# Cross-attention and experts in one block, with the first expert's weights and row buffers prepared in the last routing step

### Which function is being tuned?

```python
def reference(x, ctx, Wq, bq, Wk, bk, Wv, bv, Wo, bo, Wg, W1, b1, W2, b2):
    # attention, head width 16
    n = layernorm(x)
    q, k, v = heads(n @ Wq + bq), heads(ctx @ Wk + bk), heads(ctx @ Wv + bv)
    x = x + merge(softmax(q @ k.T / 4) @ v) @ Wo + bo
    # experts, E = 8, K = 2
    xf = layernorm(x).reshape(4096, 256)
    topv, topi = top_k(softmax(xf @ Wg), 2)
    gates = topv / sum(topv)
    cap = ceil(4096 * 2 / 8 * 1.05)            # 1076 rows for each expert
    pos = place of each (token, choice) in its expert, in token order
    keep = pos < cap
    rows of each expert, gathered: h = gelu(rows @ W1 + b1); y = h @ W2 + b2
    return x + sum over both choices of (gate * keep * y)
```

### What was edited?

The two blocks become one. The experts' function now makes its buffers before the main block and returns its parts, which the attention's engine programs call:

- The buffers of the attention's first stages are allocated in a scope that ends before the experts' buffers are made; the buffers of the context stage and the late buffers lie on the right side of memory. The late buffers can now lie over the context buffers from which keys are still being stored, so SyncE (before the load of `xr`) and VectorE (before the first reciprocal) wait at step 1 until those stores have landed.
- The first expert's raw weights are loaded at step 7 instead of 8. ScalarE makes their high parts at the end of step 7. VectorE makes the low parts in step 8, the first behind the reciprocal, the second behind the table's sum.
- `xin` is cleared by GpSimd in step 8, instead of by VectorE after the attention.
- The list of slots of the first expert, `near`, is written by VectorE directly, ahead of `slots`, and GpSimd starts the gathers on it.

```diff
+        def keys_kept(eng):
+            eng.wait_ge(cs["diag"], 16 * (B - 1))
+            eng.wait_ge(cs["kept"], 16 * 24)
+            eng.wait_ge(cs["kept_low"], 16 * 12)
...
 sync_step:
             if f_on:
                 sp.wait_ge(s["x1_ready"], after(SUB * j))
+                if k == 1:
+                    keys_kept(sp)
                 sp.dma_start(xr[:], xv[j]).then_inc(s["xr_loaded"], 16)
-            if not b_on and f_on:
+            if k == NCH - 1:
                 sp.dma_start(whole["w1raw"][:], w1[0]).then_inc(whole["s_w"], 16)
                 sp.dma_start(whole["w2raw"][:], w2[0]).then_inc(whole["s_w"], 16)
...
 act_step:
             if b_on:
                 act_group(act, k, NG - 1)
+            if k == NCH - 1:
+                ffn["high"](act)
...
 dve_step:
             if f_on:
                 dve.wait_ge(s["dt_ready"], after(NG * (j + 1)))
+                if k == 1:
+                    keys_kept(dve)
                 dve.wait_ge(s["rb_psum"], after(2 * j))
                 dve.reciprocal(rd[:], dt[:]).then_inc(s["rd_ready"], 1)
+            if k == NCH:
+                ffn["low"](dve, 1)
...
                 add_table(dve, j)
+                if k == NCH:
+                    ffn["low"](dve, 3)
                 choose(dve, j)
...
 finish_table:
+            dve.scalar_tensor_tensor(out=ffn["near"][0][:], in0=token[:, 0:ETILES], scalar=-1.0,
+                                     in1=empty[:, 0:ETILES], op0=ALU.add, op1=ALU.add)\
+               .then_inc(whole["e"]["near_ready"], 1)
             dve.scalar_tensor_tensor(out=whole["slots"][:], in0=token[:], scalar=-1.0, in1=empty[:],
...
 pool_step:
                                    ALU.add).then_inc(s["xr_bias"], 1)
+                if k == NCH:
+                    ffn["clear"](pool)
                 variance_root(pool, j, mv2, ve2, rs2, "x2")
...
         @block.gpsimd
         def _(pool):
             steps(pool, pool_step)
+            pool.wait_ge(s["x1_stored"], after(16 * NCH))
+            ffn["gpsimd"](pool)
...
 experts:
+    def high_first(act):
         act.wait_ge(s_w, after(32))
         act.activation(w1h[0][:], w1raw[:], ACT.Copy).then_inc(s["w_high"], 1)
         act.activation(w2h[0][:], w2raw[:], ACT.Copy).then_inc(s["w_high"], 1)
...
-    @block.vector
-    def _(dve):
-        for one in xin:
-            dve.memset(one[:], 0.0).then_inc(s["x_clear"], 1)
-        for part in (1, 3):
-            split_weights(dve, 0, 0, part)
+    def low_first(dve, part):
+        split_weights(dve, 0, 0, part)
+
+    def vector_experts(dve):
         rest_x(dve, 0, 0, 0)
...
-    @block.gpsimd
-    def _(pool):
-        pool.wait_ge(whole["s"]["slots_ready"], after(1))
+    def clear_rows(pool):
+        for one in xin:
+            pool.memset(one[:], 0.0).then_inc(s["x_clear"], 1)
+
+    def gpsimd_experts(pool):
         for u in range(2):
             pool.wait_ge(whole["row_stored"][u], after(16 * NCH // 2))
         for c in range(NX):
             pool.wait_ge(added[c], 16)
-        nearby(pool, 0, 0)
         for c in range(2):
             pool.wait_ge(s["x_clear"], after(c + 1))
             gather(pool, 0, 0, c)
+        pool.wait_ge(whole["s"]["slots_ready"], after(1))
         pairs(pool, pool_pair)
```

More of the change, by code:

```diff
@@ L158, in build, with attention_and_experts @@
         banks = [top.enter_context(nc.psum_tensor(f"bank{i}", [P, 512], F32)) for i in range(8)]
[L159 to L167, removed]
+        attention_and_experts(nc, top, whole, passed, banks, rows,
+                              x, ctxT, watt, wg, bcols, brows, w1, b1, w2, b2, cst, out)
+def attention_and_experts(nc, ctx, whole, passed, banks, rows,
+                          x, ctxT, watt, wg, bcols, brows, w1, b1, w2, b2, cst, out):
     sb = lambda name, shape, dt: ctx.enter_context(nc.sbuf_tensor(name, shape, dt))
@@ L172, in attention_and_routing @@
     ident = cc[:, C_ID:C_ID + P]
-    wq = sb("wq", [P, KC, D], F32)
     wo = sb("wo", [P, KC, D], F32)
@@ L181, in attention_and_routing @@
     ones = sb("ones", [P, P], BF16)
-    kst = sb("kst", [KROWS, NT, TW], F32R)
-    vst = sb("vst", [TW, NT, P], F32)
-    vf = sb("vf", [S, B, D], F32)
     k_tiles = nc.dram_tensor("k_tiles", (B, P, NT, TW), F32, kind="Internal").ap()
     k_diag = nc.dram_tensor("k_diag", (B, P, 2 * 8 * S), F32, kind="Internal").ap()
[L188 to L193, removed]
-    half = sb("half", [P, SUB], F32)
[L195 to L202, removed]
+    half = sb("half", [P, SUB], F32)
     st2 = sb("st2", [P, SUB, 6], F32)
@@ L206, in attention_and_routing @@
     rs2 = sb("rs2", [P, SUB], F32)
-    NP = 4
-    pr = sb("pr", [TW, NP, CH], F32)
     ou = sb("ou", [P, 2, CH], F32)
@@ L239, in attention_and_routing @@
     empty = sb("empty", [TT, NTILES], F32)
[L242 to L251, removed]
+    NP = 4
@@ new lines, in attention_and_experts @@
+    with ExitStack() as attention:
+        brief = lambda name, shape, dt: attention.enter_context(nc.sbuf_tensor(name, shape, dt))
+        wq = brief("wq", [P, KC, D], F32)
+        kst = brief("kst", [KROWS, NT, TW], F32R)
+        vst = brief("vst", [TW, NT, P], F32)
+        vf = brief("vf", [S, B, D], F32)
+        kbm = brief("kbm", [P, 2, 8 * S], F32R)
+        xt = brief("xt", [P, SUB, D], F32)
+        st = brief("st", [P, SUB, 6], F32)
+        mv = brief("mv", [P, SUB, 2], F32)
+        ve = brief("ve", [P, SUB], F32)
+        rs = brief("rs", [P, SUB], F32)
+        xn = brief("xn", [P, SUB, D], F32)
+        xT = brief("xT", [P, KC, CH], F32)
+        qh = brief("qh", [P, 2, CH], F32R)
+        ql = brief("ql", [P, 2, CH], F32R)
+        mx = brief("mx", [P, SUB, H], F32)
+        nm = brief("nm", [P, SUB, H], F32)
+        nmt = brief("nmt", [H, CH], F32R)
+        qs = brief("qs", [KROWS, 2, NT, CH], F32R)
+        pr = brief("pr", [TW, NP, CH], F32)
+        with ExitStack() as pre:
+            psb = lambda name, shape, dt: pre.enter_context(nc.sbuf_tensor(name, shape, dt, side="right"))
+            wkv = row[:, 0].rearrange("p i d -> p (i d)")[:, 0:2 * KC * D].rearrange("p (a k d) -> p a k d", a=2, k=KC)
+            cx = row[:, 1].rearrange("p i d -> p (i d)")[:, 0:KC * B * S].rearrange("p (k c) -> p k c", k=KC)
+            bv_row = psb("bv_row", [P, D], F32)
+            kf = ou[:, :, 0:B * S]
+            kh = psb("kh", [P, 2, B * S], F32R)
+            kl = psb("kl", [P, 2, B * S], F32R)
+            kbh = psb("kbh", [P, B, 2, 8 * S], F32R)
+            kbl = psb("kbl", [P, B, 2, 8 * S], F32R)
@@ L292, in _ @@
             pool.memset(lo_hot[:], 0.0).then_inc(cs["tables_clear"], 1)
[L295 to L299, removed]
+    late = lambda name, shape, dt: ctx.enter_context(nc.sbuf_tensor(name, shape, dt, side="right"))
+    xr = late("xr", [P, SUB, D], F32)
+    rd = late("rd", [P, CH], F32)
+    ot = late("ot", [P, 2, CH], F32)
+    x1 = late("x1", [P, SUB, D], F32)
+    x2t = late("x2t", [P, KC, CH], F32)
     QS = 16 * 19
@@ L305, in attention_and_routing @@
     SC, PV = banks[4:6], banks[6:8]
+    ffn = experts(nc, ctx, whole, passed, banks, rows, w1, b1, w2, b2, out)
     def steps(eng, step):
@@ L504, in _ @@
             steps(sp, sync_step)
+            ffn["sync"](sp)
             sp.wait_ge(s["x1_stored"], after(16 * NCH))
@@ L664, in _ @@
             pe_table(pe, NCH)
+            ffn["tensor"](pe)
         def act_group(act, k, g):
@@ L719, in _ @@
             steps(act, act_step)
+            ffn["scalar"](act)
         def statistics(dve, src, c, stats, name, tiles):
@@ L942, in _ @@
             finish_table(dve)
+            ffn["vector"](dve)
         def pool_step(pool, k, u, n, ln_on, a_on, b_on, f_on):
@@ L1013, in experts @@
     s, x_in, added, s_w = whole["e"], whole["x_in"], whole["added"], whole["s_w"]
-    block = ctx.enter_context(nc.Block())
     def pairs(eng, turn):
@@ L1040, in sync_pair, with sync_experts @@
                 sp.dma_start(w2raw[:], w2[e + 1]).then_inc(s_w, 16)
-    @block.sync
-    def _(sp):
+    def sync_experts(sp):
         sp.dma_start(b1s[:], b1).then_inc(s["b1_loaded"], 16)
@@ L1101, in pe_pair, with tensor_experts @@
             layer2(pe, *one)
-    @block.tensor
-    def _(pe):
+    def tensor_experts(pe):
         transpose_x(pe, 0, 0, 0)
@@ L1129, in act_pair @@
                     round_x(act, (c + 1) % NX, q + 1, (NX * eo + c + 1) % 2)
-    @block.scalar
-    def _(act):
+    def high_first(act):
         act.wait_ge(s_w, after(32))
@@ L1135, in _, with scalar_experts @@
         act.activation(w2h[0][:], w2raw[:], ACT.Copy).then_inc(s["w_high"], 1)
+    def scalar_experts(act):
         act.wait_ge(s["b1_loaded"], after(16))
@@ L1257, in _ @@
             pool.wait_ge(added[c], after(48 * E, 16))
+    return dict(near=near, sync=sync_experts, tensor=tensor_experts, high=high_first, scalar=scalar_experts,
+                low=low_first, vector=vector_experts, clear=clear_rows, gpsimd=gpsimd_experts)
 def kernel(**inputs):
```

### Where does the old version spend its time?

How to read it: one execution, slowest core, us unless ns; L and a number is a source line. 1 busy time by engine, 2 the same in 40 slices (tenths; PEclk the granted TensorE clock), 3 DMA queues, 4 the chain that set the end, 5 groups by cost and what they waited for, 6 DMA issues and landing times.

```text
span 789.7 us, 12181 instructions
## 1 busy us (share of the span) xinstructions
PE 698.5 (88%) x4160; PEld 576.8 (73%) x4160; DVE 451.9 (57%) x1135; ACT 348.7 (44%) x668; POOL 376.0 (48%) x363
## 2 busy tenths in 40 slices
PE   4768799999999987608999999999999999999993
PEld 2334455565555644408999999999999999999993
DVE  3675388878888666462554735536446464364431
ACT  2125153544535434024555545455454545554551
POOL 1530113413143135054475775766757667666643
PEclk8779899999999998657999999999999999999997
DMA  5679837766784736114151251522403425122222
GB/s 189 165 148 233 220 61 177 199 153 139 170 236 82 176 72 222 43 42 152 26 158 24 45 144 22 155 32 33 147 20 80 116 29 159 41 33 45 39 32 25
DMA packets 57330, 84.58 MB, mean 107 GB/s; under 512 B 20825, under 2 KB 45331, under 8 KB 54973
## 3 DMA queue, kind: packets, MB, share of 16 engines
q1 hardware_dynamic: 42053, 65.67, 30.5%
q0 software_dynamic: 14784, 17.47, 13.3%
q10 hardware_dynamic: 432, 0.66, 0.2%
HBM read 41.82 MB, written 20.68 MB: 79 GB/s over the span
## 4 chain that ended last, share of the span: by engine, by line
PE 35%; POOL 11%; issue 6%; DVE 2%; ACT 0%; DMA 0%; POOLq 0%; DVEq 0%; ACTq 0%
PE bank L1084 18%; PE bank L1068 15%; POOL out L1236 5%; POOL xin L1211 4%; POOL b2g L1227 2%; DVE ys L1170 1%; PE bank L1052 1%; DVE hl L1180 0%; DMA xin<-rows,near 0%; ACT hh L1126 0%; POOL near L1203 0%; ACT hf L1126 0%; DVE xl L1157 0%; POOLq L1236 0%; ACT xh L1114 0%
## 5 line engine op out<-in xcount | busy, mean ns | idle before, releaser
L1180 DVE TENSOR_TENSOR hl<-hf,hh 128x360 fp32r<-128x360 f32 x192 | 114.5, 602 | 194.8 <-ACT hf L1126 194.8
L1236 POOL DMA_INDIRECT out<-ys,near x72 | 131.9, 1832 | 131.4 <-DVE ys L1170 108.1
L1126 ACT ACTIVATE hh<-bank,b1s 128x360 fp32r<-128x360 f32 x192 | 107.8, 561 | 195.5 <-issue 100.2
L1084 PE MATMUL bank<-w2h,hh 128*120 128x256 f32 x576 | 162.4, 282 | 3.9 <-DVE ys L1170 3.4
L1084 PE MATMUL bank<-w2l,hh 128*120 128x256 f32 x576 | 162.0, 281 | 0.0
L1084 PE MATMUL bank<-w2h,hl 128*120 128x256 f32 x576 | 161.9, 281 | 0.0
L1211 POOL DMA_INDIRECT xin<-rows,near x72 | 97.1, 1349 | 27.5 <-issue 19.5
L1084 PEld LDWEIGHTS bank<-w2h,hh 128*120 128x120 f32 x576 | 104.6, 182 | 6.4 <-issue 5.3
L683 ACT ACTIVATE pr<-bank 102x512 f32<-102x512 f32 (+1 forms) x96 | 55.8, 592 | 117.4 <-PE bank L520 117.0
L1126 ACT ACTIVATE hf<-bank,b1s 128x360 f32<-128x360 f32 x192 | 106.2, 553 | 0.0
L1084 PEld LDWEIGHTS bank<-w2l,hh 128*120 128x120 f32 x576 | 104.7, 182 | 0.0
(11 more groups left out here) (125 smaller groups left out, 988.8 us busy)
## 6 DMA issues: line engine op xcount, KB each, us to landing
qs<-qh SPq DMA_DIRECT2D x96, 128.0 KB, 2.5
w1raw<-w SPq DMA_DIRECT2D x8, 1024.0 KB, 4.8
w2raw<-w SPq DMA_DIRECT2D x8, 1024.0 KB, 8.4
qs<-ql SPq DMA_DIRECT2D x48, 128.0 KB, 2.5
rows<-row SPq DMA_DIRECT2D x8, 528.0 KB, 3.4
xt<-x SPq DMA_DIRECT2D x8, 512.0 KB, 6.2
xr<-x SPq DMA_DIRECT2D x8, 512.0 KB, 5.2
out<-x SPq DMA_DIRECT2D x8, 512.0 KB, 3.1
```

The source lines that it names most:

```text
L1084: mm = pe.matmul(YB[t][0:TT, 0:D], h_[:, m % NH, TT * t:TT * t + TT], w_[eo][:, m, :], start=first, stop=final)
L1126: act.activation(h_[:, m % NH, 0:n], HB[at % 3][:, 0:n], ACT.Gelu_apprx_tanh, bias=b1s[:, e, m:m + 1]).then_inc(s[ready], 1)
L1180: dve.tensor_tensor(hl[:, m % NH, 0:n], hf[:, m % NH, 0:n], hh[:, m % NH, 0:n], ALU.subtract)\
L1236: pool.indirect_dma_start(out[:, :], bass.IndirectOffsetOnAxis(ap=near[eo][:, 3 * c + t:3 * c + t + 1].bitcast(U32), axis=0), ys[0:TT, y0, ...
```

### How fast was the old version?

| | |
|---|---|
| median of three runs | 792.0 us |
| time of the profiled execution | 791.45 us |
| its span | 789.7 us |
| mean granted clock of TensorE | 0.937 |
| TensorE busy | 698.5 us (88%) |
| VectorE, ScalarE, GpSimd busy | 451.9, 348.7, 376.0 us |
| TensorE granted clock from 325 to 365 us | 0.50 |
| median of the key stores (`k_tiles`), issue to landing | 2.1 to 2.6 us |

### What did the forecast say?

Around the change TensorE was taken as bounded by a handover, not its own work. 5 us saved less 1.3 lost gave about 3.7: from 792.0 to 788.3 us, 8 times in 10 between 785.0 and 791.8.

### What happened to the run time?

The edit saved 0.88% of the run time.

The changed kernel takes 785.53 us (median of 4 runs, 784.73 to 786.64), the kernel before 792.02 us beside it: a ratio of 0.9912, 95% interval 0.9892 to 0.9931. The profiled execution has a span of 783.5 us against 789.7, 6.2 us less.

What follows compares the result with a forecast made beforehand.

Steps and rivals of the forecast that it cites:

- the handover from routing to the experts: From the table of slots to TensorE's first rows: clearing and splits moved ahead save 2.8 to 5.5 us, taken as 5.
- the start of the gathers: After the last table of slots, ready at 345.72 us: the gathers were to start at about 345.9.
- The first split in the last routing step: On VectorE before the normalisation: about 2.2 us of split fills a hole of 2.27 us, costing next to nothing.
- The wait at step 1: Reciprocal and loads wait for the key stores, landing near 84 us: 1.3 us lost on the path.
- this delay: At step 1, the block-diagonal keys TensorE waits for were to land 0 to 2.5 us later than before.

### Why was the prediction right in direction and too small in size?

I forecast 788.3 us, 3.7 us less than before, and the kernel took 785.53 us, 6.5 less and inside the range of 785.0 to 791.8. The main cause was named rightly: the handover from routing to the experts. It went from 11.50 to 7.28 us, 4.22 of the 6.2 us that the span lost. One step of the sum had the wrong sign, and two terms had the wrong size. That the time lies in the range is in part luck, as these misses pull against each other.

**The handover: right in mechanism, 5 forecast, 4.22 measured.** In the kernel before, VectorE cleared the row buffers and then split the first expert's weights beside the gathers: they took 3.83, 1.77 and 1.08 us. In the changed kernel they take 1.22, 1.09 and 1.08. With clearing and splits both put back behind the table, and nothing else, the kernel took 789.53 us (ratio to the kernel before 0.9966, against 0.9912 for the changed kernel), the handover was 11.14 us and the first gather 3.66. The splits alone cost 1.37 us, the clearing alone 0.67. The two together cost 3.86, more than their sum of 2.04, because the clearing delays the splits until they lie fully beside the gathers, and a gather beside a split is held up until the split has ended. In all five traces in which the splits ran beside the gathers, the first two gathers end 0.96 to 1.09 us behind the end of the split in their way, and a gather alone takes 1.08. The barrier between the two blocks and the copy of the list behind it were worth at most the last 0.36 us. The size was off at the start of the gathers: I had them start some 0.2 us behind the slots, and GpSimd began 1.30 us behind them.

The Trainium skill, "GPSIMD Engine Reference", section "Key points", says that GpSimd shares its SBUF interfaces with VectorE and names VectorE's instructions with two SBUF inputs as one source of contention. The traces agree: the split, which reads two buffers in SBUF, stretches a gather, whereas VectorE's clearing, which reads none, left the first gather at 1.22 us, though only the last 0.4 us of the clearing ran beside it.

**The first split in the last routing step: "next to nothing" forecast, 0.8 us measured.** I laid its 2.2 us into a hole of 2.27 us of VectorE. It took 4.24 us beside GpSimd's bias add, 2.34 us long; the add kept its length, and the split ended 2.16 us behind it, about the split's length alone, so it hardly moved while the add ran. VectorE's normalisation behind it (the writes of `ot`) ended 12.01 us after the row store of step 7 instead of 11.16. From that row store to the end of the table of slots the kernel took 39.25 us instead of 38.42. The three kernels traced with the split in this step took 39.25 to 39.37 us, and four of the five without it 38.35 to 38.49. The fifth, with clearing and splits both put back, took 39.20: its output projection ran at a granted clock of 0.50 from 318 to 319 us, where the kernel before had 1.00. So the clock alone can move this stretch by as much as the split did. With the clearing taken away from GpSimd the split still took 4.23 us; that it is the bias add rests on these traces and was not tried by moving or shortening the add. What I missed is that a hole on VectorE is only a hole for such a split if GpSimd does not work beside it.

**The wait at step 1: 1.3 us of cost forecast, 1.7 us of gain measured.** This step failed in its sign. The new wait holds VectorE's reciprocal and SyncE's loads in step 1 until the keys have been stored. I reckoned only with what the late reciprocal pushes back. In the kernel before, the matmuls that spread the reciprocal ran early, at 81.94 us, and TensorE then stood idle for 5.47 us until the keys for the maxima had landed; its granted clock went to 0.50 (1.2 GHz) and stayed there into the window from 94 to 96 us. The output projection, from 92.42 us, ran mostly at that level and took 5.23 us. With the wait, the spreading matmuls move into that gap. They run at the low level themselves, 3.47 us instead of 1.88, but in time in which TensorE had to wait for the keys anyway, and the clock is back at 1.00 (2.4 GHz) when the projection comes: 3.61 us. In all six kernels traced with the wait the projection took 3.61 or 3.62 us. The stretch from the store of step 0's maxima to the row store of step 1 fell from 51.01 to 49.33 us. The kernel before with only this wait added on both engines ran in 0.9981 (0.9968 to 0.9994) of its time, and with the wait on VectorE alone in 0.9970 (0.9955 to 0.9985), the stretch being 49.60 and 49.03 us. The changed kernel with the reciprocal's buffer in a place of its own, so that it runs early without the wait, took 51.13 us there and 788.85 us in all. The load of the keys for the maxima went out 1.07 us later with the wait (83.88 against 82.81 us) and landed 6.7 us later in both kernels, so the maxima began at 90.62 instead of 89.52: this delay was forecast, and the clock more than pays it back. Taking the waits out does not win it back, though: with the early reciprocal that load took 7.9 us to land, and the maxima began as late, 21.59 us behind the store against 21.66 with the wait and 20.40 before.

The Trainium skill, "TensorE: Matmul & The Clock Gate", section "Part 1: The HAM clock gate", calls the throttled state the default, from which activity releases the engine. The trace agrees: 0.50 behind the gap, and 1.00 from 90 us on where matmuls had run from 86.27.

**The sum.** Forecast: -5 for the handover, +1.3 for the wait. Measured in the two traces: -4.22 for the handover, -1.68 for step 1, +0.83 for the last step, -0.81 in the six steps between, and -0.3 elsewhere. The -0.81 has no cause in the change that I can show: that stretch is between 186.3 and 188.1 us in all kernels run here. So the handover came out 0.8 us short of the forecast and the last step cost 0.8 us that I had put at nothing, against 3.0 us the other way at the wait and 1.1 us that no step explains. The medians fit these parts: the wait alone on the kernel before is worth 1.5 us by its ratio (2.4 on VectorE alone), and putting clearing and splits back costs the changed kernel 4.3 us.

### What carries over to other kernels?

A preparation on VectorE that reads two buffers in SBUF was not free beside GpSimd here, neither for the gathers that GpSimd issues nor, beside an elementwise operation of GpSimd, for VectorE itself; look for a hole that both engines have. Put back one by one, the two preparations seemed to cost 2.04 us; put back together they cost 3.86, so test such a pair together too. Before a wait is counted as a cost, look at what TensorE does in the gap around it: small matmuls moved from ahead of a gap into it can be worth more than their delay, as the big ones behind it then run at full clock.

### What did the runs show of the hardware that I had not expected?

- Of two elementwise operations that overlap, GpSimd's bias add (two SBUF inputs, 2.34 us) kept its time, and VectorE's split went from 2.23 to 4.24 us; it ended 2.14 to 2.16 us behind the add in three traces. With an indirect transfer it was GpSimd that gave way: the split kept 2.23 to 2.28 us and the gather went from 1.08 to 3.66 or 3.83 us, though that gather had begun 0.35 to 0.51 us ahead of the split.
- From the write of the list of slots to the start of the first gather GpSimd needs 1.45 us, though it had been idle since 340.84 us and the profile shows no other wait; undisturbed, the third gather follows the second in 1.39 or 1.40 us, and TensorE starts 2.93 to 3.07 us after the third has begun.
